# The 3x3 taps of a gated convolution block, from fp32 products to products of fp16 halves

## The diff under test

The image and the folded tap weights are each split into a high and a low fp16 half. The weights' two halves take rows 0 to 15 and 16 to 31 of each block of 32, so one operand of 96 columns holds both; it is multiplied by the image's high and then its low half, which makes six fp16 products a pair where there were three fp32 ones. The constant `spread` is loaded anew so that it sums both halves' rows. ScalarE now writes the high half and a full fp32 copy for every pair, scaled by 64, and GpSimd subtracts one from the other for the low half of pairs 0 to 5, and of 6 and 7 between its gates. Four tiles' gates (6 to 9) move ahead of VectorE's wait for the logits; shift(1) moves ahead of the exponential, shift(3) ahead of the root; each `taps(u)` waits for its own pair; the small transpose moves behind the last tap group. The diff, cut to its core:

```diff
...
         o = NBLK * C
-        xln_pad = late[:, o:o + NT * PAD * PAD].rearrange("p (t h w) -> p t h w", h=PAD, w=PAD)
-        o += NT * PAD * PAD
+        xc = late[:, o:o + NT * PX].rearrange("p (b n) -> p b n", n=2 * PX)
+        o += NT * PX
         gated = late[:, o:o + NT * PX].rearrange("p (t n) -> p t n", n=PX)
...
-        tapw = view(1024, TAPS * 96).rearrange("p (k m) -> p k m", m=96)
+        tapw = view(1024, TAPS * 48, F16).rearrange("p (k r m) -> p k r m", r=TAPS, m=32)
         coefw = view(1312, 4 * P).rearrange("p (t m) -> p t m", m=P)
         shifted = [view(at, 512) for at in (1824, 2336, 0, 512)]
         rf = view(2848, 2 * 512).rearrange("p (s n) -> p s n", s=2)
-        xc = rf
         sq = view(3872, 2 * 2 * NF).rearrange("p (s n) -> p s n", s=2)
...
-        turner = place(1, 0, 2 * HALVES * (P + E)).bitcast(F32).rearrange("p (a n) -> p a n", a=HALVES)
+        pads = wt[:, 0:2 * NT * PAD * PAD].rearrange("p (v t h w) -> p v t h w", v=2, t=NT, w=PAD)
+        turner = place(1, 2 * PIECE, 2 * HALVES * (P + E)).bitcast(F32).rearrange("p (a n) -> p a n", a=HALVES)
         wgc = turner.rearrange("p a n -> p (a n)")[:, P:P + 2 * E].rearrange("p (a e) -> p a e", a=HALVES)
...
         cc = lambda name: cst[:, CONST[name]]
-        inner = lambda t0, n: xln_pad[:, t0:t0 + n, 1:1 + H, 1:1 + W]
+        inner = lambda v, b: pads[:, v, 2 * b:2 * b + 2, 1:1 + H, 1:1 + W]
+        image = lambda b: xc[:, b, :].rearrange("p (t h w) -> p t h w", t=2, w=W)
+        channels = lambda t: xc[:, t // 2, t % 2 * PX:(t % 2 + 1) * PX].rearrange("p (h w) -> p h w", w=W)
...
                 if q == 2:
-                    sp.dma_start(cst[:, CST_FIRST:NCONST], const[:, CST_FIRST:NCONST]).then_inc(cst_rest_in, 16)
+                    sp.dma_start(cst[:, CST_FIRST:CONST["spread"].start], const[:, CST_FIRST:CONST["spread"].start])\
+                        .then_inc(cst_rest_in, 16)
             sp.dma_start(c16[:, :], const16).then_inc(c16_in, 16)
+            for r in range(TAPS):
+                for half in range(2):
+                    q = slice(32 * r + 16 * half, 32 * r + 16 * half + 16)
+                    sp.dma_start(cst[q, CONST["spread"]], const[32 * r:32 * r + 16, CONST["spread"]]).then_inc(spread_in, 16)
...
-            for b in range(POOL_PADS):
+            def low_half(b):
+
                 pool.wait_ge(tr_copied, b + 1)
-                g.tensor_copy(inner(2 * b, 2), xc[:, b % 2, :].rearrange("p (t h w) -> p t h w", t=2, w=W))\
-                    .then_inc(padded, 1)
+                for t in range(2):
+                    ins = g.tensor_tensor(out=inner(1, b)[:, t], in0=image(b)[:, t], in1=inner(0, b)[:, t], op=ALU.subtract)
+                ins.then_inc(padded, 1)
+
+            for b in range(POOL_LOW):
+                low_half(b)
                 if b == 1:
                     nc.gpsimd.memset(fb[:, 1824:2848], 0.0)
                 if b == 2:
                     nc.gpsimd.memset(fb[:, 0:1024], 0.0).then_inc(pad_zero, 1)
             for t in range(NT):
                 pool.wait_ge(gate_sig, 1 if t < EARLY_GATES else 2)
-                if t == 0:
-                    pool.wait_ge(padded, POOL_PADS)
-                if t == 2 * POOL_PADS:
-                    pool.wait_ge(tr_copied, B)
                 g.tensor_tensor(
-                    out=gated[:, t].rearrange("p (h w) -> p h w", w=W), in0=xln_pad[:, t, 1:1 + H, 1:1 + W],
+                    out=gated[:, t].rearrange("p (h w) -> p h w", w=W), in0=channels(t),
                     in1=sg[:, t, 0:H].unsqueeze(2).broadcast_to([P, H, W]), op=ALU.mult).then_inc(gate_row, 1)
+                if t in (EARLY_GATES - 1, EARLY_GATES + 1):
+                    low_half(POOL_LOW + (t > EARLY_GATES))
             for t in range(DVE_GATES, NT):
...
                 act.wait_ge(tr_done, b + 1)
-                if b >= 2:
-                    act.wait_ge(padded, b - 1)
-                if b >= POOL_PADS:
-                    nc.scalar.activation(inner(2 * b, 2), ps[:, b % 2, :].rearrange("p (t h w) -> p t h w", t=2, w=W),
-                                         ACT.Copy)
-                nc.scalar.activation(xc[:, b % 2, :], ps[:, b % 2, :], ACT.Copy).then_inc(tr_copied, 1)
+                if b == 0:
+                    act.wait_ge(pad_zero, 1)
+                nc.scalar.activation(inner(0, b), ps[:, b % 2, :].rearrange("p (t h w) -> p t h w", t=2, w=W),
+                                     ACT.Copy, scale=XS)
+                nc.scalar.activation(xc[:, b, :], ps[:, b % 2, :], ACT.Copy, scale=XS).then_inc(tr_copied, 1)
                 for t in (2 * b, 2 * b + 1):
...
                         ps[q, TAP_BANK[u], :].rearrange("p (t h w) -> p t h w", t=2, w=W)[:, :, src:src + n, :],
-                        ACT.Copy)
+                        ACT.Copy, scale=1.0 / (XS * TS))
                 a.then_inc(shift_done, 1)
             gate_sigmoids(1, slice(EARLY_GATES, NT))
             shift(0)
+            shift(1)
             act.wait_ge(exp_in, 2)
             nc.scalar.activation(s2r[:, 1, :], s2r[:, 0, :], ACT.Exp).then_inc(exp_done, 1)
-            shift(1)
             shift(2)
+            shift(3)
             act.wait_ge(mag_done, NT)
             nc.scalar.activation(mag, mag, ACT.Sqrt).then_inc(root_done, 1)
             act.wait_ge(var_g, 1)
-            deviation(grs[:, :], gmv[:, :, 1], eps_g, dev_g)
-            shift(3)
+            deviation(grs[:, :], gmv[:, :, 1], eps_g, dev_g, scale=1.0 / XS ** 2)
             nc.scalar.activation(warm[:, :], eps_c, ACT.Sigmoid)
...
                     for a in range(HALVES):
-                        m = pe.matmul(ps[:, 7, o:o + E], xc[:, b % 2, a * PX + k * P:a * PX + (k + 1) * P],
+                        m = pe.matmul(ps[:, 7, o:o + E], xc[:, b, a * PX + k * P:a * PX + (k + 1) * P],
                                       wgc[:, a, :], start=(b == 0 and k == 0 and a == 0), stop=(a == HALVES - 1),
...
             pe.wait_ge(tapw_done, 1)
-            pe.wait_ge(padded, POOL_PADS)
-            pe.wait_ge(tr_copied, B)
             def taps(u):
+
+                pe.wait_ge(padded, u + 1)
                 if u >= 2 and u != 6:
                     pe.wait_ge(shift_done, u - 1)
                 for k in range(TAPS):
-                    m = pe.matmul(ps[0:96, TAP_BANK[u], :], tapw[:, k, :],
-                                  xln_pad[:, 2 * u:2 * u + 2, 1:1 + H, k:k + W],
-                                  start=(k == 0), stop=(k == TAPS - 1))
+                    for part in range(2):
+                        m = pe.matmul(ps[0:96, TAP_BANK[u], :], tapw[:, k, :, :].rearrange("p r m -> p (r m)"),
+                                      pads[:, part, 2 * u:2 * u + 2, 1:1 + H, k:k + W],
+                                      start=(k == 0 and part == 0), stop=(k == TAPS - 1 and part == 1))
                 m.then_inc(taps_mm, 1)
...
                 taps(u)
-            pe.wait_ge(small_ready, 4)
-            pe.transpose(ps[:, 5, 256:256 + NT], s2r[:, 2, :], ident[0:NT, 0:NT]).then_inc(small_mm, 1)
             taps(4)
             taps(6)
             taps(5)
+            pe.wait_ge(small_ready, 4)
+            pe.transpose(ps[:, 5, 256:256 + NT], s2r[:, 2, :], ident[0:NT, 0:NT]).then_inc(small_mm, 1)
             pe.wait_ge(small_ready, 5)
...
+            pe.wait_ge(spread_in, 32 * TAPS)
             for u in range(NT // 2):
...
                 link(v.tensor_reduce(out=s1col, in_=prow[:, 4 * CG:5 * CG], axis=AX_X, op=ALU.add))
-                v.tensor_scalar(pcol[:, 5:14], par[:, PAR["wdw"]], vcol, None, ALU.mult)
+                v.tensor_scalar(tap32[:, 0, :], par[:, PAR["wdw"]], vcol, TS, ALU.mult, ALU.mult)
                 link(v.tensor_scalar(pcol[:, 14:15], vcol, col("bdw"), None, ALU.mult))
                 v.scalar_tensor_tensor(out=pcol[:, 15:16], in0=s1col, scalar=col("bpw"), in1=pcol[:, 14:15],
                                        op0=ALU.mult, op1=ALU.add)
-                v.memset(tapw, 0.0).then_inc(dve_step, 1)
+                v.tensor_copy(tap16[:, :], tap32[:, 0, :]).then_inc(dve_step, 1)
                 steps[0] += 1
-            def tap_weights(first, end):
+            def tap_weights():
                 dve.wait_ge(dve_step, steps[0])
-                for k in range(first, end):
-                    ins = v.tensor_scalar(tapw[:, k % TAPS, k // TAPS * 32:k // TAPS * 32 + P // CG], group,
-                                          pcol[:, 5 + k:6 + k], None, ALU.mult)
-                if end == TAPS * TAPS:
-                    ins.then_inc(tapw_done, 1)
+                v.tensor_copy(tap32[:, 1, :], tap16[:, :])
+                link(v.tensor_tensor(out=tap32[:, 2, :], in0=tap32[:, 0, :], in1=tap16[:, :], op=ALU.subtract))
+                for part in range(2):
+                    for r in range(TAPS):
+                        ins = v.tensor_tensor(out=tapw[:, :, r, 16 * part:16 * part + 16],
```

(44 more changed lines are left out.)

## What the kernel has to compute

```python
gated = gx * sigmoid(xh_g) * sigmoid(transpose(xw_g))
x1 = (gated - mu) / sqrt(var + EPS) * gn_gamma + gn_beta
dw = conv(gx, w_dw, 3x3, padding=1, one filter a channel) + b_dw
x2 = einsum('oc,bchw->bohw', w_pw, dw) + b_pw
freq_feat = fmap(abs(rfft2(gx)))[:, None] * w_fp.sum(axis=1) + b_fp
s1 = softmax(x1.mean(axis=(-2, -1)), axis=-1)
s2 = softmax(x2.mean(axis=(-2, -1)), axis=-1)
wts = einsum('bc,bchw->bhw', s1, x2) + einsum('bc,bchw->bhw', s2, x1)
return gx * sigmoid(wts[:, None] + freq_feat)
...
t = t + top-2 mixture of experts of layernorm(t)
```

## Baseline

| | before |
|---|---|
| time, median of 3 | 329.61 us (329.45 to 334.69) |
| span of the profiled execution | 328.0 us |
| TensorE busy | 302.8 us, 92% |
| VectorE busy | 246.7 us, 75% |
| ScalarE busy | 182.4 us, 56% |
| GpSimd busy | 163.7 us, 50% |
| tap products | 48 records, 21.8 us busy |

### Its profile

How to read it: one execution, slowest core, us unless ns; L and a number is a source line. 1 busy time by engine, 2 the same in 40 slices (tenths; PEclk the granted TensorE clock), 3 DMA queues, 4 the chain that set the end, 5 groups by cost and what they waited for, 6 DMA issues and landing times.

```text
span 328.0 us, 8710 instructions
## 1 busy us (share of the span) xinstructions
PE 302.8 (92%) x3018; PEld 228.6 (70%) x3018; DVE 246.7 (75%) x669; ACT 182.4 (56%) x522; POOL 163.7 (50%) x165
## 2 busy tenths in 40 slices
PE   7999999999614889999999999999999999999992
PEld 7778634567513387888888888888888888877761
DVE  4998978669898599788888989897865656565541
ACT  4556486616865275666667676767444444445430
POOL 6324922437520625664347575657664545436343
PEclk9999999999955799999999999999999999999998
DMA  7500000002379576878777877884364343424321
GB/s 210 193 3 1 0 2 1 0 32 90 106 262 313 109 247 204 219 194 201 199 191 183 220 188 201 201 222 83 70 99 85 64 83 59 74 58 60 63 34 12
DMA packets 36362, 39.63 MB, mean 121 GB/s; under 512 B 8448, under 2 KB 32992, under 8 KB 36320
## 3 DMA queue, kind: packets, MB, share of 16 engines
q1 hardware_dynamic: 29344, 29.63, 30.3%
q0 software_dynamic: 6976, 9.46, 17.0%
HBM read 29.89 MB, written 9.18 MB: 119 GB/s over the span
## 4 chain that ended last, share of the span: by engine, by line
PE 72%; DMA 11%; DVE 11%; issue 2%; POOLq 1%; ACT 1%; POOL 0%
PE ps L933 16%; DMA out<-xt,idx 9%; PE ps L918 8%; PE ps L922 8%; PE ps L920 8%; PE ps L934 8%; PE ps L778 7%; PE ps L759 3%; PE ps L872 2%; PE ps L787 2%; PE ps L791 2%; PE ps L794 2%; DMA fb<-xn_rows,idx 2%; PE ps L731 1%; PE ps L826 1%
## 5 line engine op out<-in xcount | busy, mean ns | idle before, releaser
L696 ACT ACTIVATE fb<-ps,b1t 128x128 f32<-128x128 f32 (+7 forms) x312 | 82.0, 376 | 83.0 <-issue 80.7
L933 PE MATMUL ps<-wt,fb 128*128 x312 | 117.0, 379 | 0.0
L918 PE MATMUL ps<-fb,wt 128*128 128x128 f16 (+7 forms) x624 | 114.3, 214 | 2.4 <-DVE fb L1391 2.4
L922 PE MATMUL ps<-fb,wt 128*128 128x128 f16 (+7 forms) x624 | 114.3, 214 | 0.0
L920 PE MATMUL ps<-fb,wt 128*128 128x128 f16 (+7 forms) x624 | 114.2, 214 | 0.0
L553 POOL DMA_INDIRECT out<-xt,idx x39 | 66.7, 1711 | 82.8 <-DMA out<-xt,idx 39.6
L934 PE MATMUL ps<-wt,fb 128*128 x312 | 85.0, 272 | 0.0
L918 PEld LDWEIGHTS ps<-fb,wt 128*128 x624 | 61.0, 98 | 32.6 <-issue 2.8
L541 POOL DMA_INDIRECT fb<-xn_rows,idx x39 | 51.0, 1309 | 28.5 <-issue 11.3
L920 PEld LDWEIGHTS ps<-fb,wt 128*128 x624 | 60.4, 98 | 3.3
L922 PEld LDWEIGHTS ps<-fb,wt 128*128 x624 | 60.4, 98 | 0.0
(11 more groups left out here) (208 smaller groups left out, 402.9 us busy)
## 6 DMA issues: line engine op xcount, KB each, us to landing
wt<-w SPq DMA_DIRECT2D x32, 512.0 KB, 3.9
b2t<-b SPq DMA_DIRECT2D x39, 128.0 KB, 3.5
xn_rows<-wt SPq DMA_DIRECT2D x8, 264.0 KB, 3.3
out<-xt SPq DMA_DIRECT2D x8, 256.0 KB, 2.1
xt<-x_tok SPq DMA_DIRECT2D x4, 256.0 KB, 4.5
xt<-x_tok SPq DMA_DIRECT2D x2, 512.0 KB, 7.6
b1t<-params SPq DMA_DIRECT2D x39, 4.0 KB, 2.6
fb<-xn_rows,idx POOLq DMA_INDIRECT x39, 3.8
```

Of the source, the lines that this page charges most:

```text
L696: a = nc.scalar.activation(hid[:, s, f * P:f * P + ROWS[n]], h_ps(s)[:, f * P:f * P + ROWS[n]], ACT.Gelu_apprx_tanh, bias=b1t[:, n % NBIAS ...
L918: pe.matmul(dst, hi, xT[:, s, c * P:c * P + rows], start=(c == 0 and f % 4 == 0), stop=False, skip_group_check=True)
L922: m = pe.matmul(dst, lo, xT[:, s, c * P:c * P + rows], start=False, stop=(c == DC - 1), skip_group_check=True)
L933: pe.matmul(y_ps(s), hhi[:, s, f * P:(f + 1) * P], w, start=(f == 0), stop=False)
```

## Forecast, written ahead of the run

The prediction took TensorE to bound the kernel up to 56.4 us, a second chain close behind. Maps sooner (-1.8), taps(7) (-1.5) and GpSimd's subtractions (+0.8) summed to -2.5 us: 327.2 us, range 325.0 to 330.8.

## Timing with the edit

Run time went up by 0.84%.

| | before | after |
|---|---|---|
| time, median | 329.83 us (8 runs) | 333.15 us (8 runs) |
| ratio to before, 95% interval | | 1.0084 (1.0054 to 1.0113) |
| span of the profiled execution | 328.0 us | 332.1 us |
| TensorE busy | 302.8 us | 297.4 us |
| GpSimd busy | 163.7 us | 178.2 us |

A second set of ten runs, beside the kernel before on another chip, gave 332.87 us against 330.46 (ratio 1.0057, 1.0021 to 1.0093). The change makes the kernel slower by 0.6 to 0.8%. A few disturbed runs are left out of the ratios and stand in the medians.

The account below looks back on a forecast made before the run.

Parts of the forecast that it names:

- GpSimd's work for the low half of the image, priced at 0.8 us: Up to 17.7 us: GpSimd subtracts two tiles (some 1.4 us, copied in 0.62 before), stretching VectorE's norms; plus 0.8 us.
- The taps cost TensorE 11 us less, and little of that reaches the end.: Tap groups: six fp16 products take 1.3 us, eight groups free some 11 us of TensorE; taps(7) gives 1.5 at the end.
- Four gates ahead of the wait fill VectorE's 2.36 idle us, and the maps start 1.8 us sooner.: Ahead of the maps: gates fill VectorE's idle time, root ends near 51, bterm near 54.3; maps start about 1.8 us sooner.
- TensorE idles ahead of the maps and loses its clock; 4 in 10, worth 3 us.: Gap from about 49.5 to 54.3 us: first maps at half speed for some 6 us, costing 3: 330.2 us; 4 in 10.

## Looking back

### Why the prediction was wrong

Forecast were 327.2 us, a gain of 2.5, with a range up to 330.8; measured 333.15, a loss of 3.3.

**The main cause is GpSimd's work for the low half of the image, priced at 0.8 us.** This is the step that failed. The maps wait for bterm, a small term that VectorE makes last. With the low half's borders and subtractions left out on GpSimd (the second product of each tap takes the high half again), bterm came 4.75 us sooner (54.86 against 59.61), the profiled span fell from 332.1 to 328.0, and the time from 0.6 to 0.8% above the kernel before to 0.6% below it; with the old order in both, leaving them out took the time from 332.02 to 325.91 us. Against the kernel before, the step priced at 0.8 shows in the start of the taps, 4.0 us late in one profile (40.74 for 36.73) and 2.35 in the other (39.08).

The 0.8 was taken from how long GpSimd works more. What counts is what it holds up: beside its memsets, iota and subtractions VectorE's short fp32 operations on SBUF stood still, often to the end of them. In a run with the low image's borders zeroed later, a cast of 16 columns took 2.65 us beside them, and 0.16 in the kernel before; a norm of 0.74 took 1.69 to 1.76. The kernel before had such stalls too (its third pair's norm took 1.97 us); the change put new ones on the first and the fourth pair. VectorE had no slack up to 17.7 us, so this went through TensorE's first stage to the taps, and on through the gates to bterm.

The other 1.6 us of the 4.0, and some of what follows up to bterm, is a loss that the prediction has no term for: behind the late first norm TensorE's clock stood at half speed from 9.4 to 12.8 us. It did so in three of the six profiles with all four border memsets at the start (one of these had throw-away products there and held), and in none of the other five, the kernel before among them. That ties it to the late start, but does not show it: without the low half's work TensorE waited just as long for that norm, 1.72 us, and the clock held. With the clock at 1.00 in both, leaving out GpSimd's work brings bterm 2.56 us sooner (54.86 against 57.42). Nor were the border memsets priced: over single fp16 elements they took 1.55 us for 512, where as many fp32 elements took 0.79.

The Trainium skill, in "SBUF — State Buffer", section "SBUF: two separate sides", says that GpSimd and certain VectorE operations take a common port pair as an exclusive lock for the whole instruction, so that the other one "fully blocks". For the cast the trace agrees: it ended with the memsets beside it (31.33 us and 31.30), and not at some fraction of its speed. The page counts VectorE operations with two SBUF inputs beside a GpSimd operation that reads SBUF among them; there the measurement shows less and decides: VectorE's gate products stood 0.42 us from start to next start beside GpSimd's, and 0.33 without.

**"The taps cost TensorE 11 us less, and little of that reaches the end."** Right but for the sizes. The taps keep TensorE busy for 11.6 us and not 21.8, 10.2 less. Six fp16 products take 1.5 us for a group and not the 1.3 of the forecast, three fp32 ones took 2.6 to 2.8. Of the eight groups only the one among the maps, taps(7), showed at the end, with 1.25 us and not 1.5.

**"Four gates ahead of the wait fill VectorE's 2.36 idle us, and the maps start 1.8 us sooner."** Wrong in size and sign. The wait was for two small products behind a long fp32 tap group; with the taps short and VectorE late it had shrunk to 0.8 us, as the run with the old order of gates, shifts and small transpose shows (44.80 to 45.60). The gates took 3.4 us and held the exponential and all of ScalarE's work behind it from 46.2 to 48.8; ScalarE's square root, which bterm hangs on, ended at 56.1, not 51 (at 53.5 with the old order). Put back, the order gave 0.85 us by the medians on one chip (332.87 to 332.02), within the scatter of the two. In one pair of profiles the maps started 1.28 us sooner with it (58.98 for 60.26), in the other 2.33 us later (60.41 for 58.08), since there the clock fell early, and again on the last taps, in the run with the old order alone. It is a side cause.

**"TensorE idles ahead of the maps and loses its clock; 4 in 10, worth 3 us."** It came true, in both profiles of the kernel after. The gap was 4.2 us, the half-speed stretch from about 57.2 to 64, and the first map took 4.62 us for 2.68: 1.94 us. With throw-away products in the gap the clock stayed at 1.00, the first map took 2.68, and the median was still 0.4% above before; in that run's profile no half-speed stretch is left up to the maps' end, and its last map product ends 0.19 us later than before. The fall was named as the way to 330.2 us; at the 1.94 us measured it alone would have led to 329.1, and the measured time lies beyond it because the terms for GpSimd and for the order were wrong too.

The Trainium skill, in "TensorE: Matmul & The Clock Gate", Part 1, names two levels that the activity gate sets for this clock, 1.2 and 2.4 GHz, with nothing between them. The windows of 0.61 and 0.98 stand beside ones of 0.50 and 1.00, which agrees with a change within the window.

What stays open: how GpSimd's cost (2.6 us at bterm at a full early clock, 4.75 with the early fall, 3.35 to 6.1 in the times) divides between the memsets and the subtractions, and how much of the early fall is its doing. Moving the memsets did not tell, since they stalled VectorE in the new place as well, and no kernel with the low half made on another engine was tried.

### What to carry to other kernels

Before work is put on GpSimd, look at which VectorE operations run beside it and whether that engine's next result is on the chain; price it by the stalls and not by its own busy time. A faster stage is worth only what the second chain leaves, and the waits of the old profile are gone once it is faster: a wait that is filled with work must be looked up as it will be after the change. And an engine that a change frees will idle; where TensorE idles for some 4 us ahead of its next large stage, the half-speed clock belongs in the sum.

### What the runs showed of the hardware

- A GpSimd memset over 512 single fp16 elements in pairs per row took 1.54 to 1.57 us, over as many fp32 elements 0.70 to 0.79. Over 576 elements in whole rows it took 0.58 in either type, and 0.74 once behind another memset.
- A 16-column VectorE cast that began beside a GpSimd subtraction stood through the two memsets behind it, 2.65 us in all, though a memset reads nothing. VectorE's statistics over 256 columns kept their 0.74 us for two beside GpSimd's subtractions, and the gates' products went from 0.33 us from start to start to 0.42 beside GpSimd's own.
- The clock's fall in a gap is not the same in each execution: behind the 1.7 us wait near 8 us it fell in one profile of the kernel after and held in the other.
